# The low half of the state moved to GpSimd, and the gated layer's products spread over three slots

## The diff under test

`trail_state`, the subtraction that makes `xl`, goes from VectorE to GpSimd; there it stands behind the softmax normalisation of its slot and ahead of the Newton steps. One gelu (`gate(p, 1)` on ScalarE) goes from the end of slot 17 into slot 18. Of the value products on TensorE, the first goes to the end of slot 18 and the third to the end of slot 19, and their three products with the gate on VectorE (`hidden`) go from slots 18, 19, 19 to 19, 19, 20. The intermediate of the feed-forward normalisation is written to PSUM in place of `rlog` in SBUF.

```diff
 # GpSimd
+            def trail_state(i):
+                pool.wait_ge(S["xh_set"], i + 1)
+                pool.tensor_tensor(xl[:, i % 2, :], xs[:, i % B, 0:N], xh[:, i % 2, :].bitcast(F32), ALU.subtract).then_inc(S["xl_set"], 1)
+            trail_state(0)
             def body(s):
...
                     pool.wait_ge(S["inv_set"], n + 1)
                     pool.tensor_tensor(p2, p2, rinv[:, n % 2, :].unsqueeze(2).to_broadcast([P, TT * HG, 2 * WIN]),
                                        ALU.mult).then_inc(S["pn_set"], 1)
+                i, g = divmod(s, NG)
+                if group(s) and g == 3 and i + 1 < ITERS:
+                    trail_state(i + 1)
 # ScalarE, behind the copy of the values
+                p = pair(s, 18)
+                if p is not None:
+                    gate(p, 1)
...
                 p = pair(s, 17)
                 if p is not None:
                     gate(p, 0)
-                    gate(p, 1)
 # VectorE
-            trail_state(0)
...
-                p = pair(s, 18)
+                p = pair(s, 19)
                 if p is not None:
                     hidden(p, 0)
-                p = pair(s, 19)
-                if p is not None:
                     hidden(p, 1)
+                p = pair(s, 20)
+                if p is not None:
                     hidden(p, 2)
...
-                i, g = divmod(s, NG)
-                if group(s) and g == 3 and i + 1 < ITERS:
-                    trail_state(i + 1)
                 j = pair(s, 15)
                 if j is not None:
                     dve.wait_ge(S["f_rsq"], j + 1)
-                    dve.scalar_tensor_tensor(out=rlog, in0=PS[:, 7, :], scalar=1e-5, in1=rsq, op0=ALU.add, op1=ALU.mult).then_inc(S["f_n2"], 1)
+                    dve.scalar_tensor_tensor(out=PS[:, 7, :], in0=PS[:, 7, :], scalar=1e-5, in1=rsq, op0=ALU.add, op1=ALU.mult).then_inc(S["f_n2"], 1)
                     dve.wait_ge(S["f_n2"], j + 1)
-                    dve.scalar_tensor_tensor(out=rsq, in0=rlog, scalar=-1.5, in1=r0, op0=ALU.add, op1=ALU.mult).then_inc(S["f_rs"], 1)
+                    dve.scalar_tensor_tensor(out=rsq, in0=PS[:, 7, :], scalar=-1.5, in1=r0, op0=ALU.add, op1=ALU.mult).then_inc(S["f_rs"], 1)
 # TensorE
-                    pe.wait_ge(S["f_n2"], j + 1)
+                    pe.wait_ge(S["f_rs"], j + 1)
...
             def early(s):
                 p = pair(s, 18)
                 if p is not None:
                     gate(p, 2)
-                    value(p, 0)
                 p = pair(s, 19)
                 if p is not None:
                     value(p, 1)
-                    value(p, 2)
...
             def late(s):
                 p = pair(s, 17)
                 if p is not None:
                     gate(p, 1)
+                p = pair(s, 18)
+                if p is not None:
+                    value(p, 0)
+                p = pair(s, 19)
+                if p is not None:
+                    value(p, 2)
```

More of the change, by code:

```diff
@@ L813, in _ @@
             residual(B - 1)
-            def trail_state(i):
-                dve.wait_ge(S["xh_set"], i + 1)
-                dve.tensor_tensor(xl[:, i % 2, :], xs[:, i % B, 0:N], xh[:, i % 2, :].bitcast(F32), ALU.subtract).then_inc(S["xl_set"], 1)
-            trail_state(0)
             dve.wait_ge(S["rot_set"], DEPTH)
@@ L868, in body @@
                     dve.tensor_reduce(ss[:, :], sq.rearrange("p (u d) -> p u d", d=DH), AX_X, ALU.add).then_inc(S["ss_set"], 1)
-                p = pair(s, 18)
+                p = pair(s, 19)
                 if p is not None:
                     hidden(p, 0)
-                p = pair(s, 19)
+                    hidden(p, 1)
+                p = pair(s, 20)
                 if p is not None:
-                    hidden(p, 1)
                     hidden(p, 2)
```

## The computation

```python
for i in range(DEPTH):                       # DEPTH = 6
    x = attn_layer(shift_tokens(x), Wqkv[i], q_scale[i], k_scale[i], Wo[i]) + x
    x = ffn_layer(shift_tokens(x), ln_g[i], ln_b[i], W1[i], b1[i], W2[i], b2[i]) + x

def attn_layer(x, Wqkv, qs, ksc, Wo):        # 16 heads of 64, windows of 32
    q, k, v = split(x @ Wqkv)
    q, k = l2norm(q) * qs, l2norm(k) * ksc
    ...                                      # rotary with scale on q and k
    return local_attention(q, k, v) @ Wo     # each window sees itself and the one before

def ffn_layer(x, g, bln, W1, b1, W2, b2):
    xn = (x - mean(x)) / sqrt(var(x) + 1e-05) * g + bln
    a, gate = split(xn @ W1 + b1)            # 341 columns each
    return a * gelu(gate) @ W2 + b2
```

## The kernel as it stood

| | |
|---|---|
| median of three runs | 2065.68 us |
| the profiled execution | 2061.47 us, span 2059.7 us |
| TensorE busy | 1891.5 us (92% of the span) |
| VectorE busy | 1432.5 us (70%) |
| ScalarE busy | 1460.4 us (71%) |
| GpSimd busy | 1376.0 us (67%) |
| granted TensorE clock, mean | 0.963 of full speed |

### Its profile

The page is one execution under the profiler, slowest core; times in us unless marked ns, Lnnn a source line. Parts: engine busy times, 40 slices in busy tenths (PEclk is TensorE's granted clock), DMA queues, the critical chain, the costliest instruction groups (busy, mean ns, idle before and its releaser), DMA issues. The chain is left out here.

```text
span 2059.7 us, 55276 instructions
## 1 busy us (share of the span) xinstructions
PE 1891.5 (92%) x21082; PEld 1309.6 (64%) x21082; DVE 1432.5 (70%) x2253; ACT 1460.4 (71%) x2832; POOL 1376.0 (67%) x1877
## 2 busy tenths in 40 slices
PE   7999987999999999999999999999999999999996
PEld 2444445766666666766667676666667666777663
DVE  4423327778787877877787777778787877777773
ACT  2433346787878778787877878787887878787863
POOL 3212118878777777777777777778777777777770
PEclk9956789999999999999999999999999999999998
DMA  4100002322223322232222232222222222232220
GB/s 109 33 4 5 8 5 68 71 61 64 62 63 74 77 54 63 64 72 69 66 67 58 63 75 71 61 62 63 69 66 59 59 55 59 67 72 55 59 54 21
DMA packets 155267, 118.84 MB, mean 58 GB/s; under 512 B 41706, under 2 KB 153982, under 8 KB 155006
## 3 DMA queue, kind: packets, MB, share of 16 engines
q1 hardware_dynamic: 155006, 115.31, 23.9%
HBM read 18.72 MB, written 1.05 MB: 10 GB/s over the span
## 5 line engine op out<-in xcount | busy, mean ns | idle before, releaser
L460 POOL TENSOR_TENSOR arena<-arena 128x1024 f32<-128x1024 f32 x192 | 454.8, 2369 | 132.3 <-DVE arena L862 132.1
L489 POOL TENSOR_TENSOR arena<-arena,rn 128x512 f32<-128x512 f32 x384 | 392.5, 1043 | 26.0 <-issue 0.8
L468 POOL TENSOR_TENSOR arena<-arena,rinv 128x512 f32<-128x512 f32 x192 | 200.3, 1043 | 175.8 <-DVE rinv L900 171.5
L855 DVE TENSOR_TENSOR arena<-PS,rot 128x512 f32<-128x512 f32 x384 | 246.9, 684 | 75.4 <-ACT arena L622 74.7
L622 ACT ACTIVATE arena<-PS 128x512 f32<-128x512 f32 x384 | 220.4, 595 | 105.0 <-PE PS L1199 100.4
L1241 PEld LDWEIGHTS PS<-arena 128*64 128x64 f32 x6144 | 200.0, 138 | 117.4 <-ACT arena L640 56.0
L1088 PE MATMUL PS<-ident,arena 128*128 128x128 f32 x1536 | 232.9, 274 | 21.6 <-ACT arena L627 20.5
L640 ACT ACTIVATE arena<-PS 64x512 f32<-64x512 f32 x384 | 225.5, 587 | 36.4 <-PE PS L1222 34.1
L862 DVE TENSOR_TENSOR arena<-PS,rot 128x512 f32<-128x512 f32 x384 | 245.2, 679 | 0.0
L1241 PE MATMUL PS<-arena 128*64 128x64 f32 x6144 | 217.9, 224 | 28.0 <-ACT arena L640 27.3
L920 DVE TENSOR_REDUCE rmx<-PS 128x8 f32<-128x512 f32 x192 | 129.2, 673 | 158.6 <-PE PS L1256 158.6
(11 more groups left out here) (155 smaller groups left out, 3938.7 us busy)
## 6 DMA issues: line engine op xcount, KB each, us to landing
arena<-arena SPq DMA_DIRECT2D x1152, 64.0 KB, 2.0
arena<-arena SPq DMA_DIRECT2D x576, 32.0 KB, 1.9
w_raw<-in_L_ffn_Wqkv SPq DMA_DIRECT2D x48, 192.0 KB, 2.7
wo<-in_L_ffn_Wo SPq DMA_DIRECT2D x6, 512.0 KB, 4.4
w<-in_L_ffn_W SPq DMA_DIRECT2D x6, 341.0 KB, 3.7
xs<-arena SPq DMA_DIRECT2D x2, 512.0 KB, 6.5
result<-x_tok SPq DMA_DIRECT2D x4, 256.0 KB, 2.8
x_tok<-in_L_attn_x SPq DMA_DIRECT2D x1, 896.0 KB, 5.7
```

What stands on the lines that cost most here:

```text
L460: pool.tensor_tensor(t1[:, k, :], t1[:, k, :], t2, ALU.add).then_inc(S["add_set"], 1)
L468: pool.tensor_tensor(p2, p2, rinv[:, n % 2, :].unsqueeze(2).to_broadcast([P, TT * HG, 2 * WIN]), ALU.mult).then_inc(S["pn_set"], 1)
L489: pool.tensor_tensor(dst, src, norm.to_broadcast([P, TT, HG, DH]), ALU.mult).then_inc(S["qn_set"], 1)
L855: dve.tensor_tensor(t4[:, u2], qk4[:, u2], cos[:, u2].unsqueeze(2).to_broadcast([P, 2, HG, DH]), ALU.mult)
```

## A guess before measuring

TensorE, busy 92% of the span and working in order, was taken to be delayed mostly by time. Waits of 24 x 1.8 + 24 x 2 = 91 us, less 36 us regained, gave net 55 us: 2120 us, range 2070 to 2165.

## On the chip

Change in run time: +6.6%.

The changed kernel took 2200.98 us in the median of four runs (2192.01 to 2216.78), the kernel before, beside it, 2073.14 us. The ratio is 1.0661 with a 95% interval of 1.0531 to 1.0790: 6.6% slower. The chip has a second, slower state that some runs fall into; the ratios here compare runs of the fast state, the medians are of all runs.

The account below looks back on a forecast made before the run.

Parts of the forecast that it names:

- That TensorE would wait longer: Ends of every fourth slot: `xl` made later on GpSimd, TensorE waiting some 1.8 us more in the slot shown.
- That every second one, in slot 7, costs 2 us: Every second slot awaiting `xl`: three VectorE normalising steps precede the reciprocal, so 2 us, taken 24 times.
- That 36 us come back: Whole kernel: freer VectorE, split gelu block and later TensorE finding results ready remove other stalls, 36 us in all.
- the forecast took 81: VectorE: moving the subtraction away removes 48 x 1.69 = 81 us of its work.
- the third value product's wait is hidden: TensorE: the third value product waits for a VectorE step, but in a slot where `xl` is awaited anyway; no cost added.
- The case against, about 2030 us: GpSimd's chain: VectorE's lost 81 us brings `xl` before TensorE needs it, removing 31 us of waiting; over 2% faster got 0.08.

## Looking back

### Why the prediction was wrong in size

The change made the kernel 6.6% slower (ratio 1.0661, 1.0531 to 1.0790), 2200.98 us where 2120 was forecast with 2070 to 2165. The main cause: the subtraction that makes `xl`, the low part of the state, stands on GpSimd behind the softmax normalisation, which every second time must wait for VectorE's late reciprocal, and TensorE waits for `xl` before every fourth slot: 122.7 us in all, 2.56 us each time, where it waited 31.2 us in all before the change. With the subtraction alone moved to that place, the kernel before took 2226.23 us (ratio 1.0822); with it put back on VectorE and all else of the change kept, the kernel took 2056.7 us (0.9976); with it on GpSimd but ahead of the normalisation, 2071.18 us (1.0085), and ahead of GpSimd's long addition too, 2023.97 us (0.9811). So it is the place in GpSimd's order, not the engine and not the other parts.

(Slots are counted 0 to 7 in each eight; `xl` is needed at the ends of slots 3 and 7, and their lengths are means from the traces; the 192 slots are 24 eights.)

- That TensorE would wait longer because the subtraction comes behind addition, small step and normalisation: right. In slot 3 the forecast was 1.8 us later, and the slot grew by 1.70. The time of the subtraction, estimated at 0.67 us, was 0.68.
- That every second one, in slot 7, costs 2 us: too little, it was 3.11 (7.33 to 10.44). The forecast named the three normalising steps ahead of the reciprocal but gave them 0.2 us more than the other slot. On VectorE the subtraction had stood ahead of them, and TensorE started right after it. On GpSimd it must follow them, the sum (0.68 us), the reciprocal (0.20), the normalisation (1.04), and then take its own 0.72. This is 24 x 1.1 = 27 us of the miss.
- That 36 us come back, from a freer VectorE, ScalarE's block of two gelus now split, and a later TensorE that finds other results ready: right in size, but the size was not worked out from anything, so that it fits is partly luck. TensorE's wait for the normalised softmax in slot 0, 1.26 us in the mean, went; at full clock slot 0 takes 9.88 us where it took 11.34, and 24 x 1.46 = 35 us. The freer VectorE is enough for it: with the subtraction at the head of its slot on GpSimd, TensorE came to slot 0 earlier than before (slot 7 took 7.13 us against 7.33), and slot 0 took 9.94 us all the same. VectorE's work fell by 66 us where the forecast took 81.
- What was left out, and so the step that failed: a longer wait was priced at its length alone, and what it does to TensorE's clock at nothing. After it TensorE's clock was at half for a while, and the four transposes that take 0.60 us took 1.06. With matmuls of no use in the wait, which bring no `xl` earlier, the changed kernel took 2133.54 us (ratio 1.0289), its pipeline 53 us shorter, at a mean clock of 1.00 in place of 0.96. The clock took more than those 35 us.
- That the third value product's wait is hidden behind that for `xl`: right in the changed kernel. With the subtraction back on VectorE the product waits 24.5 us in all and `xl` 6.1, where the kernel before waited 31.2 for `xl`, and the kernel is level with before; with it at the head of the slot, the product's wait is what is left in slot 3.
- The case against, about 2030 us: it asked that `xl` come before TensorE needs it. VectorE's lost work does not bring that about, but an earlier place on GpSimd does, and then took 2023.97 us.

The sum as measured, over 24 eights: slots 3 and 7, 24 x (1.70 + 3.11) = 115 us; slot 0 without its old wait, -35; the clock, +53; together 133, and the pipeline's eights grew by 134. (The clock's term is the difference between the eights of the two kernels with and without the matmuls in the wait, so that the sum closes proves little by itself.) The forecast had 91 - 36 = 55. Of the 79 us between, the clock is 53 and slot 7 is 27; slots 3 and 0 are within 3 us of the forecast.

The Trainium skill, "TensorE: Matmul & The Clock Gate", section "HAM oscillation — how this bites in real kernels", tells that a matmul engine that waits for its data in every turn of a loop can lose its full clock each time and run the next work cold. The trace agrees: half clock stands behind the waits of 3.2 us on average in 19 of 20 slots 0, behind those of 1.9 us in 6 of 20 slots 4, and, with the subtraction ahead of the normalisation, in none of 40 such slots, with waits of 0.9 us on average.

### What to carry to other kernels

When work goes to another in-order engine, look first at where in that engine's order it lands: what stands ahead of it, and what that waits for. An operation whose inputs are long there and that others wait for belongs ahead of those that wait for late results; here one place earlier, ahead of the normalisation, was worth about 120 to 130 us, and the head of the slot about 175. And price a wait of TensorE by more than its length: where it grows to two or three microseconds in every turn, read the granted clock behind it.

### What the runs showed of the hardware

- Useless matmuls in TensorE's waits (2.76 us of them in a wait of 3.2, half as many in the wait of 1.9) made the kernel 67 us faster (2200.98 to 2133.54), 53 us of it in the length of the slots of the profiled executions.
- A wait of two microseconds was enough to bring half clock in some turns of the loop, with TensorE busy for 87% of the whole span. In the changed kernel a slot 4 with such a stretch took 11.07 us, one without 9.51. The length of the wait alone does not decide it: with the subtraction alone moved, waits of 3.1 us on average led to half clock in 11 of 20 slots 4.
- GpSimd holds VectorE up when both work from SBUF: the subtraction with both inputs there took 416 ns at best and 1692 in the median, and 47 of the 48 on VectorE ended 0.28 or 0.29 us after the GpSimd operation that was under way when they began; the normalising step with both inputs in SBUF took 1222 ns in the mean, beside that addition in 23 of 24 cases, and 692 with one in PSUM. The Trainium skill, "SBUF — State Buffer", section "SBUF: two separate sides", says that the two engines share a port pair as an exclusive lock, held for the whole instruction, and that VectorE needs it for two SBUF inputs. The rows agree. GpSimd's addition, which started first, took 2369 ns in the mean before and 2367 after.
